# Stacked query and key parts of an attention stage through device memory, and a new order table for five engines

### Which function is being tuned?

```python
q = split_heads(h @ Wq.T + bq)          # 8 heads of 32 features
k = split_heads(h @ Wk.T + bk)
v = split_heads(h @ Wv.T + bv)
scores = jnp.einsum('bhqd,bhkd->bhqk', q, k) * scale
scores = jnp.where((adj == 0)[None, None, :, :], -jnp.inf, scores)
attn = jax.nn.softmax(scores, axis=-1)
out = jnp.einsum('bhqk,bhkd->bhqd', attn, v)
return out.transpose(0, 2, 1, 3).reshape(b, n, D_MODEL) @ Wo.T + bo
```

### What does the change do?

The stacks: each part is written in three transfers to a scratch tensor `parted` in device memory as it is ready (`c_part`), and each pair of heads is then read back in one transfer for the query and one for the key (`c_stack`); before, every head was stacked by six transfers from `qk_part` itself. A semaphore counts a pair instead of a head. The two maxima rows of a pair are written by two transfers instead of four, and `c_qk_hi` waits for the writes to scratch instead of for the stacks.

The order: `RUNS` is new for every engine, and `AHEAD` names, for each engine and chain, how many of the chain's first steps run a turn early, for the next graph; they stand at the end of the turn's list unless the run lengths reach them. There is one more turn ahead of the first, in which only those steps run. In chain b the `elu` of a tile now directly follows its `elu_exp`.

```diff
--- before.py
+++ after.py
@@ -83,10 +83,7 @@
     for j in range(NI):
         s += [("dve", "score", (j,)), ("pool", "mask", (j,)), ("act", "prob", (j,))]
     for i in range(NI):
-        s += [("pe", "pv", (i,)), ("dve", "recip", (i,)), ("act", "elu_exp", (i,))]
-        if i:
-            s += [("dve", "elu", (i - 1,))]
-    s += [("dve", "elu", (NI - 1,))]
+        s += [("pe", "pv", (i,)), ("dve", "recip", (i,)), ("act", "elu_exp", (i,)), ("dve", "elu", (i,))]
     for c in range(2):
         s += [("pe", "turn", (c,)), ("act", "turned", (c,))]
     s += [("pool", "add_b2", ())]
@@ -117,11 +114,11 @@
     def qk(g):
         out = []
         for t in range(2):
-            out += [("pe", "qk", (g, t)), ("act", "qk_hi", (g, t)), ("dve", "qk_lo", (g, t))]
+            out += [("pe", "qk", (g, t)), ("act", "qk_hi", (g, t)), ("dve", "qk_lo", (g, t)), ("sp", "part", (g, t))]
         return out
 
-    def stack(h):
-        return [("sp", "stack", (h, 0)), ("sp", "stack", (h, 1))]
+    def stack(p):
+        return [("sp", "stack", (p, 0)), ("sp", "stack", (p, 1))]
 
     def far(p, n):
         h, k = 2 * p + n % 2, n // 2
@@ -138,7 +135,7 @@
         return out
 
     PAIRS = NG * G // 2
-    s += qk(0) + stack(0) + stack(1) + stack(2) + stack(3)
+    s += qk(0) + stack(0) + stack(1)
     for p in range(2):
         s += [("pe", "v", (p,)), ("act", "v_copy", (p,))]
     for p in range(PAIRS + 1):
@@ -154,7 +151,7 @@
         if p:
             s += [("pe", "far_pv", (p - 1, NI - 1)), ("act", "far_out", (p - 1,))]
             if p + 1 < PAIRS:
-                s += stack(2 * p + 2) + stack(2 * p + 3)
+                s += stack(p + 1)
         if p and p % (G // 2) == 0:
             g = p // (G // 2) - 1
             s += [("pe", "sum_turn", (g,)), ("dve", "far_recip", (g,)), ("pe", "recip_rows", (g,)), ("dve", "far_norm", (g,))]
@@ -173,34 +170,45 @@
 
 
 
+AHEAD = {
+    "pe": {"a": 0, "b": 0, "c": 2},
+    "dve": {"a": 4, "b": 7, "c": 6},
+    "act": {"a": 3, "b": 0, "c": 5},
+    "pool": {"a": 1, "b": 5, "c": 2},
+    "sp": {"a": 1, "b": 0, "c": 12},
+}
+
+
 RUNS = {
-    "sp": [0, 0, 9, 1, 0, 11, 0, 1, 1],
...
+    "sp": [0, 1, 15, 1, 0, 2],
 }
 
 
 def engine_order(chains, engine):
-    left = {c: [(c,) + step for step in steps if step[0] == engine] for c, steps in chains.items()}
+    left = {c: [] for c in chains}
+    for c, steps in chains.items():
+        own, n = [step for step in steps if step[0] == engine], AHEAD[engine][c]
+        left[c] = [(c, 0) + step for step in own[n:]] + [(c, 1) + step for step in own[:n]]
     order = []
     for n, count in enumerate(RUNS[engine]):
         c = "abc"[n % 3]
         order += left[c][:count]
         left[c] = left[c][count:]
-    return order + left["c"] + left["b"] + left["a"]
+    return order + sorted(left["c"] + left["b"] + left["a"], key=lambda step: step[1])
 
 
 def gnn_stack_kernel(nc, x, adj, adj_t, w_heads, a_heads, w_out, a_out, w1, b1, w2, b2, gamma, beta,
@@ -303,6 +311,9 @@
         s_id, s_apart, s_slot = sem("identity_ready"), sem("wait_kept_apart"), sem("slot_wait_kept_apart")
 
 
+        parted = nc.dram_tensor("parted", [NG, 2, G, 3, DH, N], F32, kind="Internal").ap()
+
+
         PER = dict(
             a_loaded=16, a_stats=NI, a_aggr=NI, a_var=1, a_rstd=1, a_shift=1, a_norm=NI, a_hi=2, a_lo=2, a_wh=NH * NI,
             a_rowmax=NH * NI, a_small=6, a_brow=NH, a_score=NH * NI, a_mask=NH * NI, a_prob=NH * NI, a_recip=NH * NI,
@@ -314,21 +325,21 @@
             l_wh=2, l_rowmax=NI, l_small=6, l_brow=1, l_score=NI, l_mask=NI, l_prob=NI, l_wh_added=1, l_recip=NI, l_sum=NI,
             c_stats=2 * NI, c_aggr=2 * NI, c_var=2, c_rstd=2, c_shift=2, c_norm=2 * NI, c_bo=1, c_hi=4, c_lo=4,
             c_qk_hi=2 * NG, c_qk_lo=2 * NG, c_v=2, c_near_max=HEADS2 * NI, c_max_hi=PAIRS, c_max_lo=PAIRS,
-            c_max_row=64 * PAIRS, c_far_prob=HEADS2 * NI, c_far_out=PAIRS, c_frecip=2 * NG, c_recip_wide=NG,
+            c_max_row=32 * PAIRS, c_q_parted=48 * NG, c_k_parted=48 * NG, c_far_prob=HEADS2 * NI, c_far_out=PAIRS, c_frecip=2 * NG, c_recip_wide=NG,
             c_ctx=NG, c_o=2, c_mj_sum=2, c_mj_hi=2, c_mj_lo=2, c_mi=NI, c_out=2, c_stored=16)
         S = {n: sem(n) for n in PER}
         full_sem = {c: [sem(f"{c}_bank{i}_full") for i in range(n)] for c, n in BANKS.items()}
-        s_stack = [sem(f"c_stack_slot{i}_filled") for i in range(QRING)]
-        STACKED = 6 * 16
+        s_stack = [sem(f"c_stack_slots{i}_filled") for i in range(QRING // 2)]
+        STACKED = 2 * 16
 
         def after(name, b, n):
 
             v = b * PER[name] + n
             return (s_init, 1) if isinstance(v, int) and v <= 0 else (S[name], v)
 
-        def stacked(b, h):
-
-            return s_stack[h % QRING], b * (HEADS2 // QRING * STACKED) + (h // QRING + 1) * STACKED
+        def stacked(b, p):
+
+            return s_stack[p % 2], b * (PAIRS // 2 * STACKED) + (p // 2 + 1) * STACKED
 
 
         def a_bank_of(step, args):
@@ -425,19 +436,20 @@
         block = ctx.enter_context(nc.Block())
 
 
-        FIRST, LAST = LAG["c"] + 1, B - 1
+        EARLY = max(ahead["a"] for ahead in AHEAD.values()) > 0
+        FIRST, LAST = LAG["c"] + 1, B - 1 - EARLY
 
         def turns(engine, steps, name):
             order = engine_order(CHAINS, name)
 
             def run(turn):
-                for chain, e, step, args in order:
-                    graph = turn - LAG[chain]
-                    ahead = graph + 1 if step.startswith("next_") else graph
-                    if not isinstance(turn, int) or 0 <= graph and ahead < B:
-                        steps[chain + "_" + step](ahead, *args)
-
-            for t in range(FIRST):
+                for chain, ahead, e, step, args in order:
+                    graph = turn - LAG[chain] + ahead
+                    loaded = graph + 1 if step.startswith("next_") else graph
+                    if not isinstance(turn, int) or 0 <= graph and loaded < B:
+                        steps[chain + "_" + step](loaded, *args)
+
+            for t in range(-1 if EARLY else 0, FIRST):
                 run(t)
             with engine.Fori(FIRST, LAST) as t:
                 run(t)
@@ -493,31 +505,35 @@
                 sp.wait_ge(*after("b_ffn", b, 2))
                 sp.dma_start(b_tile[:, :, :], x_v[b]).then_inc(S["b_reloaded"], 16)
 
-            def c_stack(b, h, t):
-                g, at = h // G, slice(DH * (h % G), DH * (h % G) + DH)
-                if h >= QRING and t == 0:
-                    sp.wait_ge(*after("c_far_prob", b, far_tile(h - QRING, NI - 1) + 1))
+            def c_part(b, g, t):
+
+                sp.wait_ge(*after("c_qk_lo", b, 2 * g + t + 1))
+                for r, part in enumerate(((0, 0, 1), (2, 3, 2))[t]):
+                    sp.dma_start(parted[g, t, :, r, :, :], qk_part[:, part, :].bitcast(F32))\
+                        .then_inc(S[("c_q_parted", "c_k_parted")[t]], 16)
+
+            def c_stack(b, p, t):
+                if t == 0 and p >= 2:
+                    sp.wait_ge(*after("c_far_prob", b, far_tile(2 * p - 3, NI - 1) + 1))
                     sp.sem_inc(s_slot, 1)
-                ring, parts = ((qs, (0, 0, 1)), (ks, (2, 3, 2)))[t]
-                sp.wait_ge(*after("c_qk_lo", b, 2 * g + t + 1))
-                for r, part in enumerate(parts):
-                    sp.dma_start(ring[r * DH:(r + 1) * DH, h % QRING, :].bitcast(F32),
-                                 qk_part[at, part, :].bitcast(F32)).then_inc(s_stack[h % QRING], 16)
+                g, h = p // 2, 2 * (p % 2)
+                sp.wait_ge(*after(("c_q_parted", "c_k_parted")[t], b, 48 * (g + 1)))
+                sp.dma_start((qs, ks)[t][0:3 * DH, h:h + 2, :].bitcast(F32),
+                             parted[g, t, h:h + 2].rearrange("h r d n -> (r d) h n")).then_inc(s_stack[p % 2], 16)
 
             def c_max_rows(b, p):
                 for r, name in ((0, "c_max_hi"), (1, "c_max_lo")):
                     sp.wait_ge(*after(name, b, p + 1))
-                    for k in (0, 1):
-                        sp.dma_start(qs[3 * DH + r:3 * DH + r + 1, (2 * p + k) % QRING, :]
-                                     .rearrange("p (i n) -> p i n", i=NI).bitcast(F32),
-                                     negm[k * NI:(k + 1) * NI, r, :].bitcast(F32)).then_inc(S["c_max_row"], 16)
+                    at = 2 * (p % 2)
+                    sp.dma_start(qs[3 * DH + r:3 * DH + r + 1, at:at + 2, :].rearrange("p k (i n) -> p (k i) n", i=NI)
+                                 .bitcast(F32), negm[:, r, :].bitcast(F32)).then_inc(S["c_max_row"], 16)
 
             def c_store(b):
                 sp.wait_ge(*after("c_out", b, 2))
                 sp.dma_start(out_v[b], y_x[:, :, :]).then_inc(S["c_stored"], 16)
 
             sp.wait_ge(s_init, 1)
-            turns(sp, {"a_next_load": a_next_load, "b_reload": b_reload, "c_stack": c_stack, "c_max_rows": c_max_rows,
```

(32 more changed lines are left out.)

### Where does the old version spend its time?

The page is one execution under the profiler, slowest core; times in us unless marked ns, Lnnn a source line. Parts: engine busy times, 40 slices in busy tenths (PEclk is TensorE's granted clock), DMA queues, the critical chain, the costliest instruction groups (busy, mean ns, idle before and its releaser), DMA issues.

```text
span 3274.0 us, 48101 instructions
## 1 busy us (share of the span) xinstructions
PE 2679.2 (82%) x15179; PEld 2000.2 (61%) x15300; DVE 1875.1 (57%) x5359; ACT 1365.2 (42%) x2633; POOL 690.7 (21%) x554
## 2 busy tenths in 40 slices
PE   1577898989889798879989888978979898897757
PEld 1465667675666667566766657666766757674433
DVE  4445656565666666566666656666565656564332
ACT  1233454534444453544445453444445344442322
POOL 0213122221212221221212222121222223120110
PEclk9889999999999898999989998999989999997867
DMA  3000101111010101101010110101010110101010
GB/s 117 1 7 7 37 17 34 26 28 27 14 41 20 37 17 34 27 13 41 14 37 17 34 27 23 31 15 37 17 41 19 34 27 8 39 14 30 18 35 17
DMA packets 73391, 88.31 MB, mean 27 GB/s; under 512 B 15616, under 2 KB 47360, under 8 KB 73088
## 3 DMA queue, kind: packets, MB, share of 16 engines
q1 hardware_dynamic: 73088, 84.60, 9.7%
HBM read 25.30 MB, written 8.39 MB: 10 GB/s over the span
## 4 chain that ended last, share of the span: by engine, by line
issue 49%; PE 24%; POOL 13%; DVE 7%; ACT 3%; SPq 1%; DMA 1%; POOLq 0%; DVEq 0%; another core or an unknown queue 0%; ACTq 0%
PE a_bank L815 8%; POOL xp L552 5%; PE c_bank L420 3%; PE a_bank L420 2%; PE c_bank L1030 2%; POOL bp L578 1%; POOL bp L557 1%; POOL o_x L573 1%; POOL y_x L589 1%; PE c_bank L951 1%; POOL b_norm_t L545 1%; PE c_bank L1008 1%; POOL o_x L563 1%; SPq L504 1%; ACT b_tile L681 1%
## 5 line engine op out<-in xcount | busy, mean ns | idle before, releaser
L815 PE MATMUL a_bank<-whx,xp 128*128 128x259 f32 x2048 | 537.5, 409 | 61.9 <-DVE wh L1230 28.1
L1325 DVE CUSTOM_DVE_ANT_0 c_bank<-mask_n,c_bank 128x512 f32<-128x512 bf16 x512 | 352.1, 698 | 409.5 <-PE c_bank L951 406.8
L552 POOL TENSOR_TENSOR xp<-xp,mask_t 128x512 f32<-128x512 f32 x256 | 293.2, 1162 | 1320.9 <-DVE xp L1207 1320.9
L815 PEld LDWEIGHTS a_bank<-whx,xp 128*128 128x128 f32 x2048 | 401.8, 203 | 153.8 <-DVE wh L1230 32.9
L734 ACT ACTIVATE yp<-c_bank 128x512 f32<-128x512 f32 x512 | 298.1, 594 | 399.8 <-PE c_bank L967 204.6
L951 PE MATMUL c_bank<-ks,qs 96*128 96x512 f32 x512 | 267.6, 541 | 117.8 <-DMA ks<-qk_part 103.1
L420 PE MATMUL a_bank<-wo_hi,a_fr 128*128 128x258 f32 x1024 | 253.2, 327 | 47.7 <-DVE a_fr L1168 42.1
L965 PE MATMUL c_bank<-qs,ks 98*128 98x512 f32 x512 | 254.4, 508 | 30.2 <-DMA qs<-negm 11.9
L981 PE MATMUL c_bank<-yp,ones 128*32 128x512 f32 x1024 | 260.8, 607 | 4.7 <-issue 4.7
L982 PE MATMUL c_bank<-yp,y_v 128*32 128x512 f32 x1024 | 260.9, 607 | 0.0
L951 PEld LDWEIGHTS c_bank<-ks,qs 96*128 96x128 f32 x512 | 101.1, 206 | 236.4 <-DMA ks<-qk_part 84.7
(11 more groups left out here) (215 smaller groups left out, 5441.9 us busy)
## 6 DMA issues: line engine op xcount, KB each, us to landing
qs<-qk_part SPq DMA_DIRECT2D x384, 64.0 KB, 2.0
ks<-qk_part SPq DMA_DIRECT2D x384, 64.0 KB, 2.0
x_in<-in_x_dram SPq DMA_DIRECT2D x16, 512.0 KB, 3.8
b_tile<-in_x_dram SPq DMA_DIRECT2D x16, 512.0 KB, 3.8
out_dram<-y_x SPq DMA_DIRECT2D x16, 512.0 KB, 2.9
qs<-negm SPq DMA_DIRECT2D x256, 2.0 KB
whx<-in_w_heads_dram SPq DMA_DIRECT2D x2, 512.0 KB, 4.3
yp<-in_adj_dram SPq DMA_DIRECT2D x1, 1024.0 KB, 8.3
```

Source lines behind the costliest of these rows:

```text
L552: pool.tensor_tensor(xp[:, n % XRING, :], xp[:, n % XRING, :], mask_t[:, j, :], ALU.add)\
L815: last = pe.matmul(bank_at("a", "pv", h, i)[:, 0:D + 3], t, whx[:, j, h, 0:D + 3], start=(j == 0), stop=(j == NI - 1))
L1325: dve.tensor_tensor_reduce(tile[:, :], mask_n[:, i, :], tile[:, :], 1.0, LOWEST, ALU.add, ALU.max, max_t[:, (h // 2) % 2, (h % 2) * NI + i ...
```

### How fast was the old version?

| | before |
|---|---|
| time, median of 3 runs | 3280.61 us (3278.89 to 3280.94) |
| profiled execution, its own time | 3275.81 us |
| its span | 3274.0 us |
| TensorE matmuls busy | 2679.2 us (82%) |
| VectorE busy | 1875.1 us (57%) |
| ScalarE busy | 1365.2 us (42%) |
| GpSimd busy | 690.7 us (21%) |
| mean granted TensorE clock | 0.922 of full speed |
| transfers, mean | 88.31 MB, 27 GB/s |

### What did the forecast say?

The prediction took each turn to be bound by TensorE plus its gaps: 3280.6 us less 65 at turn starts and 35 at the stacks gives about 3180 us, range 3110 to 3275 us.

### Did it help?

The kernel now needs 4.3% more time.

The kernel after takes 3418.54 us (median of 4 runs, 3412.19 to 3429.19), the kernel before 3279.75 us beside it: a ratio of 1.0426, 95% interval 1.0399 to 1.0453. The forecast was 3180 us, faster.

The account below looks back on a forecast made before the run.

Parts of the forecast that it names:

- What bounds the kernel: A turn is bound by TensorE, 174 of 200 us busy, plus its gaps, about 13%; only gaps can be won.
- The wait at the turn's start: The a-chain's first transpose waits for normalised x_in, 132.9 us; 101.3 us open, two thirds won by early steps, 65 us.
- The wait for the stacks: A pair's first scores wait for stacked parts, 103.1 us in 45 waits; a net 35 us won.
- the trip through device memory: Parts written to scratch and read back: up to 6.7 us (2.9 out, 3.8 in) instead of 2.0 us.
- these two gaps: TensorE's waits for normalised x_in at turn starts and for a pair's stacks: 65 and 35 us won.
- the matmuls stay the same: TensorE's matmul work is unchanged, so only its gaps can be won.
- The strongest way to the other side: First scores too close behind projection: 16 graphs pay 4.7 us each (75 us), edge gain lost; about 3355 us; slower 0.15.
- edge gain: The gain at turn starts, 65 us; the rival had the new table lose it elsewhere.

### Why was the prediction wrong?

The main cause of the slowdown is that each write to the scratch tensor in device memory keeps only a quarter of the 16 DMA engines busy, because the outermost dimension of its destination is the 4 heads. Six writes of 1.5 MB in all ran at a DMA share of 0.26 and about 100 GB/s, and the read behind them was issued 20.7 us after the first write. With the scratch laid out so that the 128 rows are outermost, and nothing else changed but the order of the stacked rows, the share was 1.01, the rate 379 GB/s, that time 6.5 us (11.5 instead of 20.5 at a graph's second group of heads), and the kernel took 3110.24 us instead of 3418.54. With one unused row behind each head in that fast layout, it took 3423.0 us again, and with one behind each pair of heads, so 2 outermost, 3860.17 us. A packet took 84 ns at any of these widths; what changed was how many were in flight at once, mostly 4 in the kernel after and 16 in the fast layout.

**What bounds the kernel.** That TensorE with its gaps sets the turn was right. That only gaps change holds roughly for the kernel after, whose matmuls were busy 10.3 us more, and not for the new order by itself, as told below. Its idle time over the span, 594.8 us before, was 725.6 us after, and 442.1 us with the new order and the old direct transfers (span less busy time in each).

**The wait at the turn's start, forecast as 65 us won.** The mechanism was right. The forecast took 101.3 us as open and let a third of that come back as other waits. The wait for the normalised input fell by 93.3 us, from 132.9 to 39.6, in the kernel after as in the one with the new order and the old direct transfers; only the 31.5 us at the start of the program and a few short ones stay. Something did come back: with direct transfers TensorE's other waits, all but this one and the one for the stacks, grew by 29.0 us together, and the first scores waited 42.7 us instead of 9.7 for VectorE's row maxima.

**The wait for the stacks, forecast as 35 us won.** This is the step that failed. I took the trip through device memory as up to 6.7 us, from the landing times of two transfers of 512 KB that have 128 rows outermost, and carried their times over to transfers of another shape. From the first write to the landing of the key's read it took 24.4 us (median of the trips in the trace), 17.7 us more than assumed, and instead of falling by 35 us the wait grew by 146.5, from 103.1 to 249.6 us. The diff showed the shape, `[4, 32, 512]`, and I didn't read it. The price had a smaller fault beside it: it took one 512 KB write where six writes with 1.5 MB stand ahead of the key's read, and with 128 rows outermost the trip still took about 11 us at a graph's first group of heads. The Trainium skill states the rule (page "DMA: Bandwidth & Descriptors", section "Why a DMA increments its semaphore by 16 and not by 1"): a transfer gets the largest number of engines up to 16 that divides the outermost dimension of both its sides. The runs agree: 2, 4 and 128 outermost gave shares of 0.13, 0.26 and 1.01.

**The new order as a whole, forecast only through these two gaps.** It is worth far more: with the transfers of the kernel before and the new order, the kernel took 3058.42 us, 218.3 us below the kernel before. In the two traces, whose spans lie 224.3 us apart, the turn-start wait gives 93.3 us and the wait for the stacks 88.4 us (103.1 to 14.7), of which 29.0 us came back as other waits, so 152.7 us less idle time where the forecast had 100. The remaining 71.6 us are a term that the forecast put at nothing, with "the matmuls stay the same": the same matmuls were busy 2607.6 us instead of 2679.2, at a mean granted clock of 0.960 instead of 0.922. Which share of all this the table, the early steps and the two fewer transfers for the maxima rows have was not tried.

**What the slow writes cost beside the wait for the stacks.** The kernel after and the one with its order and direct transfers lie 365.4 us apart in the profiled executions. TensorE waits 234.9 us longer for the stacks and 65.2 us longer for ScalarE's `whx` (86.4 against 21.2, once in each of ten passes of the loop), its other waits are 16.6 us shorter together, and its matmuls are busy 81.9 us longer, at a granted clock of 0.914 instead of 0.960 (a little less than that, as the second trace lacks 122 matmul records). The first two belong together: where TensorE waits for `whx`, it waits that much less for the stacks behind it.

**The strongest way to the other side** was named as this trip, standing too close behind the projection, at 4.7 us per graph plus a lost edge gain. The trip was the place, but the edge gain was not lost. The extra over the 2.0 us of a direct transfer, taken there as 4.7 us, was 22.4 us, in two trips per graph. How much is hidden depends on the order: writes with 4 outermost cost 333.1 us against writes with 128 outermost in the order of the kernel before, and 305.2 us in the new one (138.8 + 166.4).

**Is the way through device memory itself worth it?** No, even with 128 rows outermost. Fewer and larger transfers cost 51.9 us with the new order (166.4 against 218.3 us won) and 48.8 us with the old one, there against a kernel that writes its maxima rows by four transfers. Direct stacks landed 2.0 us after issue each, and the first scores could start with the first head; the trip with 128 rows outermost had the key's read landed about 11 us after the first write at the start of a graph. First scores still waited 36.7 us for it over the span, against 14.7 us with direct transfers.

### What carries over to other kernels?

Before forecasting a transfer, read the outermost dimension of both of its sides, and price it by a row of the same shape, with all the transfers that must land before the one that is waited for: a DMA share that stands at 2/16 or 4/16 while a queue has work, as 0.13 and 0.26 here, is the sign of a transfer on 2 or 4 engines. Lay scratch out so that the partitions are the outermost dimension of the write (the reads here had 96 rows outermost in every layout); a contraction doesn't mind in which order its rows are stacked, as long as both operands have the same. When a change has two parts with opposite effects, run each alone: here 218 us won stood behind 357 us lost.

### What did the runs show that I had not expected?

Slow writes hold up transfers that have nothing to do with them. The load of `x_in` landed after 10.1 us in the kernel after, and after 3.9 us with the new order and either 128 rows outermost or direct transfers. Of these, only the kernel after issues that load while its writes are still under way. SyncE itself is held: in the turns shown, six writes took 3.7 us to issue with 128 outermost, 9.3 us with 4 and 21.6 us with 2.

In a pass of the loop engines stand still for nothing that the profile shows. The loop returns 10 times, and these waits of the kernel after, put down to "issue", come 10 times, once in each pass that follows a return and never in the first pass:

```profile
DVE c_bank L1340 <- issue: 63.2, 10, 6.9
ACT b_tile L670 <- issue: 61.3, 10, 6.4
...
ACT y_v L736 <- issue: 39.4, 10, 4.0
```

The first two of them in the kernel with 128 rows outermost in scratch, and then in the one with the new order and direct transfers:

```profile
DVE c_bank L1340 <- issue: 31.2, 10, 3.3
...
ACT b_tile L670 <- issue: 20.8, 10, 2.5
```

```profile
DVE c_bank L1339 <- issue: 31.5, 10, 3.4
...
ACT b_tile L668 <- issue: 19.6, 10, 2.3
```

At `b_tile` alone a pass costs ScalarE 2.0 us with direct transfers and 6.1 us with the slow writes, and TensorE then waits 8.5 to 8.9 us for ScalarE's `whx` instead of 1.8 to 2.5. With 2 outermost the wait at `b_tile` is no longer than with 4 (52.3 us in ten), so it does not simply follow the rate of the writes. With 128 rows outermost the loop's first pass, which no return precedes, took 172.5 us and the ten others 178 to 185 (starts of the transposes of `x_in`); in the kernel after it was 196.8 against 196 to 202 us. There the pass after it waits 8.5 us more for `whx`, but 11.9 instead of 22.1 us for the stacks: the stall takes its time out of that wait. That the engines wait there for their code, which comes by DMA as well, fits the traces, but was not tried alone. The Trainium skill, "Runtime: NRT & Kernel Launch", section "Instruction fetch mechanics", says that a taken branch to code that isn't at hand makes the engine wait for a fetch by DMA; ten waits for ten returns agree with it, though no run here shows the fetch itself.
